# A decoder of two cross-attention layers: constants, warm products and last weights moved, and four engine orders rewritten

## What was changed

It does six things: the constants are written by GpSimd inside the one block, and their first readers wait for them; 12 more products on the constant tile stand between the first key projection and the first query projection; the last layer's weights have memory of their own and are loaded with the fifth group's; `all_ones` moves from the start to the middle; the last pair's last residual and store are made in two halves of columns; and the orders of all four engines are new.

```diff
 PE_ORDER = """
-    project_k:0.0 value_output project_q:0.0 transpose_k:0.0.0 project_k:0.1 project_q:0.1 context_project:0.0
+    project_k:0.0 on_constants:12 project_q:0.0 value_output transpose_k:0.0.0 transpose_k:0.0.1 project_k:0.1 project_q:0.1
...
-    output_project:13 attend:14 transpose_probs:15 output_project:14 attend:15 column_sums:0 column_sums:1
-    transpose_u:0 output_project:15 column_sums:2 column_sums:3 transpose_u:1 last_ffn:0 last_ffn:1
+    output_project:13 attend:14 column_sums:0 transpose_probs:15 column_sums:1 output_project:14 attend:15
+    column_sums:2 transpose_u:0 column_sums:3 output_project:15 last_ffn:0 transpose_u:1 last_ffn:1.0 last_ffn:1.1
 """
 DVE_ORDER = """
-    all_ones layer_stats:0 normalise:0 max_k:0.0 max_q:0.0 subtract_q:0.0 max_k:0.1 max_q:0.1 subtract_q:0.1
+    layer_stats:0 max_k:0.0 normalise:0 max_q:0.0 subtract_q:0.0 max_k:0.1 sum_q:0.0 reciprocal_q:0.0 layer_stats:1
...
-    f1_loaded = [(raw_kq[0][:, 0:HIDDEN], raw_kq[0][:, HIDDEN:2 * HIDDEN]),
...
-    f1_w = [w_kq[0][:, part, 0:HC * HIDDEN].rearrange("p (c n) -> p c n", c=HC) for part in range(2)]
+    f1_weights = [f1_loaded[:, c, :] for c in range(HC - 1)] + [sq[:]]
+    f1_low_parts = [f1_low_c[:, c, :] for c in range(HC - 1)] + [f1_low_last[:]]
+    f1_scales = [w_in[:].rearrange("p c n -> p (c n)")[:, 0:HIDDEN], w_out[:], yn[:], yT[:]]
+    f1_w = [[f1_high_c[:, c, :] for c in range(HC)], f1_low_parts]
...
+                if group == F1_GROUP:
+                    sp.wait_ge(S["zt_done"], HP)
+                    for c in range(HC):
+                        load_f1(c)
                 if group >= 2:
...
-                        if group == L1_KV and h == 0:
-
-                            sp.wait_ge(S["kq_low"], PIECES * L1_KV)
-                            for c in range(HC - 1):
-                                load_f1(c)
-            sp.wait_ge(S["wo_low"], PIECES * (L1_KV - 1) + PIECES // 2)
-            load_f1(HC - 1)
...
+            for n, (k, half) in enumerate(((0, None), (1, 0), (1, 1))):
+                sp.wait_ge(S["out_ready"], n + 1)
...
             pe.wait_ge(S["ones_ready"], 1)
-            for _ in range(WARM_PRODUCTS):
-                nc.tensor.matmul(gmp[:, 0:P], same_batch[:], same_batch[:], start=True, stop=True)
+
+            def on_constants(count):
+
+                for _ in range(count):
+                    nc.tensor.matmul(gmp[:, 0:P], same_batch[:], same_batch[:], start=True, stop=True)
+
+            on_constants(WARM_PRODUCTS)
...
+                if p == 0 and j == 0 and b == 0:
+                    pe.wait_ge(S["const_made"], 3)
...
         @block.gpsimd
         def _(pool):
+            nc.gpsimd.memset(ident[:], 0.0).then_inc(S["const_made"], 1)
...
+            pool.wait_ge(S["const_made"], 2)
+            nc.gpsimd.affine_select(out=ident[:], in_=ident[:], compare_op=ALU.not_equal, fill=1.0, base=0,
...
-        with nc.Block() as block:
-            @block.gpsimd
-            def _(pool):
-                nc.gpsimd.memset(consts[:, 0:LN_COL], -0.5)
...
```

More of the change, by code:

```diff
@@ L44 @@
 WARM_PRODUCTS = 15
-LAG = 3
+F1_GROUP = 5
 ATTENTION_STEPS = L1_KV * HP
@@ new lines @@
+    transpose_keys:3 transpose_queries:3 keys_values:5 attend:1 scores:3 transpose_keys:4 transpose_probs:2
+    transpose_queries:4 queries:5 output_project:1 transpose_keys:5 keys_values:6 scores:4 attend:2 queries:6
+    transpose_keys:6 keys_values:7 transpose_probs:3 transpose_queries:5 output_project:2 scores:5 transpose_probs:4
+    attend:3 transpose_keys:7 transpose_queries:6 queries:7 output_project:3 keys_values:8 attend:4 scores:6
+    transpose_queries:7 transpose_probs:5 queries:8 keys_values:9 scores:7 attend:5 output_project:4 queries:9
@@ new lines @@
+    transpose_keys:8 transpose_queries:8 keys_values:10 transpose_probs:6 output_project:5 queries:10
+    transpose_queries:9 transpose_keys:9 attend:6 scores:8 transpose_probs:7 keys_values:11 queries:11
+    transpose_keys:10 output_project:6 transpose_queries:10 scores:9 keys_values:12 attend:7 transpose_keys:11
+    transpose_queries:11 queries:12 transpose_probs:8 scores:10 output_project:7 keys_values:13 transpose_probs:9
+    scores:11 attend:8 transpose_queries:12 queries:13 transpose_keys:12 attend:9 transpose_probs:10
@@ L94 @@
[L94 to L103, removed]
@@ L124 @@
-    f1_high:3 u_high:0 u_high:1
+    exp_k:0.0.0 exp_k:0.0.1 scale_value_output copy_k:0.0.0 copy_k:0.0.1 exp_q:0.0 exp_k:0.1.0 exp_k:0.1.1
+    context_evacuate:0 copy_k:0.1.0 copy_k:0.1.1 exp_q:0.1 context_high context_keys:0 exp_k:0.2.0 exp_k:0.2.1
+    weights:2 exp_q:0.2 copy_q:0.0.0 context_evacuate:1 copy_q:0.0.1 exp_k:0.3.0 exp_k:0.3.1 copy_k:0.2.0
+    copy_k:0.2.1 exp_q:0.3 copy_q:0.1.0 copy_q:0.1.1 kq_high:0.0 copy_k:0.3.0 copy_k:0.3.1 kq_high:0.1 exp_k:1.0.0
+    exp_k:1.0.1 copy_q:0.2.0 context_keys:1 copy_q:0.2.1 copy_g:0 copy_k:1.0.0 copy_k:1.0.1 exp_k:1.1.0 copy_q:0.3.0
@@ new lines @@
+    exp_k:1.1.1 copy_q:0.3.1 kq_high:0.2 exp_k:1.2.0 exp_k:1.2.1 exp_q:1.0 square:0 store_output:0 weights:3
+    exp_q:1.1 copy_k:1.1.0 copy_k:1.1.1 exp_k:1.3.0 exp_k:1.3.1 kq_high:0.3 context_evacuate:2 copy_q:1.0.0
+    weights:4 copy_q:1.0.1 widen:0 exp_q:1.2 copy_k:1.2.0 copy_k:1.2.1 context_keys:2 copy_q:1.1.0 exp_q:1.3
+    copy_q:1.1.1 context_evacuate:3 weights:5 copy_k:1.3.0 copy_k:1.3.1 weights:6 copy_y:0 context_keys:3 copy_g:1
+    router_exp:0 copy_q:1.2.0 copy_q:1.2.1 copy_low:0 copy_q:1.3.0 copy_q:1.3.1 context_evacuate:4 square:1 z_high:0
@@ new lines @@
+    store_output:1 widen:1 context_keys:4 context_evacuate:5 copy_y:1 context_keys:5 weights:7 router_exp:1
+    copy_low:1 kq_high:1.0 kq_high:1.1 context_evacuate:6 square_queries:0 context_evacuate:7 wo_high:0.0 z_high:1
+    kq_high:1.2 evacuate:0 wo_high:0.1 kq_high:1.3 wo_high:0.2 wo_high:0.3 square_queries:1 evacuate:1
+    copy_queries:0 copy_keys:0 kq_high:2.0 kq_high:2.1 evacuate:2 exp_scores:0 square_queries:2 copy_keys:1
+    copy_queries:1 kq_high:2.2 context_keys:6 context_keys:7 copy_keys:2 evacuate:3 probs_high:0 wo_high:1.0
@@ L125 @@
+    copy_keys:13 evacuate:15 copy_queries:13 wo_high:6.1 wo_high:6.2 wo_high:6.3 attended_high:11 copy_queries:14
+    exp_scores:13 copy_keys:14 square_queries:15 probs_high:12 wo_high:7.0 attended_high:12 wo_high:7.1 wo_high:7.2
+    wo_high:7.3 probs_high:13 f1_high:2 copy_keys:15 exp_scores:14 copy_queries:15 attended_high:13 f1_high:3
+    probs_high:14 exp_scores:15 attended_high:14 probs_high:15 attended_high:15 u_high:0 u_high:1
 """
 POOL_ORDER = """
-    layer_rstd:0 context_root:0 normalise_q:0.0 normalise_q:0.1 weights:2 context_root:1 layer_rstd:1
@@ L138 @@
-    key_root:12 normalise_probs:9 query_root:12 key_root:13 normalise_probs:10 kq_low:7.0 kq_low:7.1 kq_low:7.2
-    query_root:13 key_root:14 normalise_probs:11 kq_low:7.3 normalise_probs:12 key_root:15 query_root:14
-    query_root:15 normalise_probs:13 normalise_probs:14 normalise_probs:15 f1_low:0 f1_low:1 f1_low:2 f1_low:3
-    u_root:0 u_root:1
+    layer_rstd:0 context_root:0 normalise_q:0.0 context_root:1 normalise_q:0.1 layer_rstd:1 normalise_q:0.2
+    weights:2 normalise_q:0.3 kq_low:0.0 kq_low:0.1 kq_low:0.2 normalise_q:1.0 weights:3 normalise_q:1.1
@@ new lines @@
+    inverse_norm:0 context_root:2 kq_low:0.3 weights:4 context_root:3 y_root:0 normalise_q:1.2 normalise_q:1.3
+    weights:5 weights:6 z_root:0 context_root:4 inverse_norm:1 context_root:5 y_root:1 weights:7 kq_low:1.0 z_root:1
+    context_root:6 context_root:7 query_root:0 kq_low:1.1 key_root:0 kq_low:1.2 kq_low:1.3 key_root:1 query_root:1
+    kq_low:2.0 key_root:2 normalise_probs:0 query_root:2 kq_low:2.1 kq_low:2.2 normalise_probs:1 query_root:3
+    key_root:3 kq_low:2.3 normalise_probs:2 key_root:4 query_root:4 kq_low:3.0 kq_low:3.1 kq_low:3.2 key_root:5
@@ new lines @@
+    query_root:5 kq_low:3.3 normalise_probs:3 key_root:6 kq_low:4.0 query_root:6 normalise_probs:4 key_root:7
+    kq_low:4.1 kq_low:4.2 kq_low:4.3 query_root:7 normalise_probs:5 kq_low:5.0 key_root:8 kq_low:5.1 query_root:8
+    key_root:9 kq_low:5.2 normalise_probs:6 kq_low:5.3 query_root:9 kq_low:6.0 key_root:10 normalise_probs:7
+    query_root:10 kq_low:6.1 kq_low:6.2 key_root:11 query_root:11 kq_low:6.3 normalise_probs:8 key_root:12
+    normalise_probs:9 f1_low:0 kq_low:7.0 query_root:12 normalise_probs:10 key_root:13 kq_low:7.1 query_root:13
@@ new lines @@
+    context_scale:1 reciprocal_q:0.2 max_k:1.0 sum_q:0.3 max_q:1.0 reciprocal_k:0 reciprocal_q:0.3 context_low
+    subtract_q:1.0 max_k:1.1 scale_mix:0 max_k:1.2 max_q:1.1 subtract_q:1.1 sum_q:1.0 reciprocal_q:1.0 max_k:1.3
+    sum_q:1.1 max_q:1.2 reciprocal_q:1.1 subtract_q:1.2 bound_sum:0 reciprocal_k:1 context_values:2 max_q:1.3
+    subtract_q:1.3 context_scale:2 sum_q:1.2 first_residual:0 context_values:3 normalise_y:0 sum_q:1.3
+    reciprocal_q:1.2 reciprocal_q:1.3 context_scale:3 router_logits:0 scale_low:0 scale_mix:1 second_residual:0
@@ new lines @@
```

(63 more changed lines are left out.)

196 lines of the change are left out of this document (72 added, 124 removed).

## The computation

```python
x = x + L0_xattn(layernorm(x), ctx)      # linear attention: softmax over head dims (q), over tokens (k)
x = x + L0_ffn(layernorm(x))             # 8 routed low-rank heads, rank 16
x = x + L1_xattn(layernorm(x), ctx)      # 32 query heads, 8 key/value heads of 128, RMS norm of q and k
W = (w_q - 128.0) * scales               # 512 x 512, scales by blocks of 32
x = x + x @ W.T                          # the last layer
```

## Where the time went without the edit

| what | value |
|---|---|
| time, median of 3 runs | 274.33 us |
| profiled execution: its span on the slowest core, core 7 | 273.6 us |
| spans of the 8 cores, 0 to 7 | 270.9, 272.0, 273.3, 270.9, 270.9, 272.4, 270.6, 273.6 us |
| mean granted clock of the 8 cores | 0.999, 0.999, 0.994, 1.000, 0.999, 1.000, 1.000, 0.994 |
| TensorE busy | 256.5 us (94%), 1716 instructions |
| VectorE, ScalarE, GpSimd busy | 176.7, 185.0, 163.1 us |
| TensorE busy in 9.2 to 15 us | 3.44 of 5.80 us, clock 1.00, transfers busy 1.01 |
| TensorE busy in 15 to 80 us | 64.2 of 65 us, clock 1.00 |
| TensorE busy in 80 to 120 us | 34.6 of 40 us, clock 1.00 |
| TensorE busy in 120 to 250 us | 129.4 of 130 us, clock 1.00 |
| TensorE busy in 250 to 263 us | 11.1 of 13 us, clock 0.87 |
| TensorE busy in 263 to 273.6 us | 7.4 of 10.6 us, clock 1.00 |

### Profiler output for the unedited kernel

One profiled execution on the slowest core, in us unless ns is written; L12 is line 12 of the kernel. 1 busy time (PEld: TensorE's weight loads), 2 busy tenths in 40 slices (PEclk: granted clock), 3 DMA queues, 4 the chain that ended last, 5 costly groups with the idle time before them and its releaser, 6 DMA issues. The chain is left out here.

```text
span 273.6 us, 5106 instructions; the slowest of 8 cores (270.6 to 273.6 us)
## 1 busy us (share of the span) xinstructions
PE 256.5 (94%) x1716; PEld 211.8 (77%) x1716; DVE 176.7 (65%) x331; ACT 185.0 (68%) x499; POOL 163.1 (60%) x178
## 2 busy tenths in 40 slices
PE   5789999999998888889999999999999999997995
PEld 5556775489948767778988898899899898896873
DVE  0397897949455455856585756754595484977654
ACT  2068889888855448898876857686858868566320
POOL 1104745675885539898696897677914874041460
PEclk9999999999999999999999999999999999999799
DMA  3979900000000650364356353253039022385002
GB/s 94 289 234 302 338 17 1 2 0 2 0 2 2 174 212 8 119 217 158 116 162 224 88 183 115 68 204 115 1 83 291 16 77 79 94 188 178 1 2 77
DMA packets 9529, 31.02 MB, mean 113 GB/s; under 512 B 1568, under 2 KB 1824, under 8 KB 9504
## 3 DMA queue, kind: packets, MB, share of 16 engines
q1 hardware_dynamic: 9216, 30.17, 35.4%
q10 hardware_dynamic: 288, 0.52, 0.7%
HBM read 30.17 MB, written 0.52 MB: 112 GB/s over the span
## 5 line engine op out<-in xcount | busy, mean ns | idle before, releaser
L1031 POOL TENSOR_TENSOR l_wkq<-raw_kq,l_wkq 128x768 fp32r<-128x768 f32 x32 | 60.8, 1911 | 4.1 <-ACT l_wkq L878 4.1
L1056 POOL TENSOR_TENSOR p_norm<-p_exp,prec 128x512 f32<-128x512 f32 x16 | 17.4, 1090 | 20.2 <-DVE prec L1299 14.5
L1385 PE MATMUL tqp<-l_wo,oT 128*128 128x512 f32 x64 | 26.6, 416 | 0.1
L878 ACT ACTIVATE l_wkq<-raw_kq 128x768 fp32r<-128x768 f32 x32 | 26.3, 847 | 0.2
L1385 PE MATMUL op<-l_wkq,latent_t 128*128 128x512 f32 x64 | 26.1, 408 | 0.2 <-DVE qs L1284 0.2
L1387 PE MATMUL tqp<-l_wo,oT 128*128 128x512 f32 x64 | 25.8, 403 | 0.0
L1386 PE MATMUL tqp<-l_wo,oT 128*128 128x512 f32 x64 | 25.8, 403 | 0.0
L1386 PE MATMUL op<-l_wkq,latent_t 128*128 128x512 f32 x64 | 25.2, 393 | 0.0
L1387 PE MATMUL op<-l_wkq,latent_t 128*128 128x512 f32 x64 | 25.2, 393 | 0.0
L933 ACT ACTIVATE p_exp<-kp,bias 128x128 f32<-128x128 f32 x64 | 22.6, 369 | 1.7 <-DVE bias L1292 1.2
L991 POOL TENSOR_TENSOR qn<-qn,qrec 128x1024 f32<-128x1024 f32 x8 | 15.1, 1902 | 9.9 <-DVE qrec L1137 9.9
(11 more groups left out here) (253 smaller groups left out, 791.2 us busy)
## 6 DMA issues: line engine op xcount, KB each, us to landing
raw_kq<-in_l_w SPq DMA_DIRECT2D x16, 768.0 KB, 5.8
raw_kv<-in_l_w SPq DMA_DIRECT2D x8, 512.0 KB, 14.5
obuf<-in_l_w SPq DMA_DIRECT2D x8, 512.0 KB, 4.3
raw_wo<-in_l_w SPq DMA_DIRECT2D x8, 512.0 KB, 5.0
raw_kq<-in_f_wq SPq DMA_DIRECT2D x3, 256.0 KB, 9.0
raw_kq<-in_f_sc SPq DMA_DIRECT2D x3, 256.0 KB, 9.7
cn<-in_ctx SPq DMA_DIRECT2D x2, 256.0 KB, 6.8
xres<-in_x SPq DMA_DIRECT2D x2, 256.0 KB, 7.7
```

What stands on the lines that cost most here:

```text
L878: nc.scalar.activation(kq(group, 0, q * KQ_PIECE, KQ_PIECE), raw_piece(raw_kq, q, KQ_PIECE), ACT.Copy).then_inc(S["kq_high"], 1)
L1031: nc.gpsimd.tensor_tensor(kq(group, 1, q * KQ_PIECE, KQ_PIECE), raw_piece(raw_kq, q, KQ_PIECE), plain(kq(group, 0, q * KQ_PIECE, KQ_PIECE) ...
L1056: nc.gpsimd.tensor_tensor(pn[:], pe_[:], spread(prec[:], P), ALU.mult).then_inc(S["p_normed"], 1)
L1385: nc.tensor.matmul(out, stationary[0], moving[0], start=first, stop=False)
```

## Expected

TensorE was taken to bound the kernel, busy 256.5 of 273.6 us. Start +1.4, end -1.8 - 1.2 - 0.4 gave -2.0; with 1.0 for the new orders, 274.3 - 3.0 = 271.3 us, range 267.8 to 274.6.

## On the chip

Slower: a run takes 1.2% more time than it did.

The changed kernel takes 278.32 us (median of 4 runs, 277.03 to 279.70) where the kernel before takes 274.28: a ratio of 1.0116, 95% interval 1.0064 to 1.0168. It is slower by 1.2%, and was forecast 1% faster. Executions in which a whole die ran at a lower clock than the other are left out of the times and ratios here.

What follows compares the result with a forecast made beforehand.

Steps and rivals of the forecast that it cites:

- the gain of 1.0 us given to the new orders between 80 and 120 us: Middle of the kernel: TensorE idles 5.4 us between 80 and 120 us, of which the new orders win 1.0.
- Start: Up to the first query projection: constants block dropped, twelve products added, 2.8 us of them new; together about 1.4 us later.
- The 1.3 us for the dropped block: At the start: without the block for the constants, everything that follows comes about 1.3 us earlier.
- the rate of the fifteen: At the start: fifteen products took 6.52 us, so the twelve new ones at the same cost take 5.2 us.
- They buy no clock here: At the start: the clock was already 1.00 in all of this stretch, so the twelve products gain no clock.
- End: Last probabilities: column sums fill the wait, 1.8 us less idle; clock kept, worth 1.2; halved residual and store, 0.4.
- The halved residual and store: At the end: making the last residual and store in halves saves some 0.4 us.
- The way to the other side: Products' 5.2 us all on the path, new 1 us wait, end wait kept: 276.8 us; slower by over 1%, chance 0.10.
- filled waits: At the start: 2.4 us of the twelve products fill existing TensorE waits (0.92, 0.73 and 0.72 us).

## Looking back

### Why the prediction was wrong

**Main cause.** The changed kernel took 278.32 us (ratio 1.0116, 1.0064 to 1.0168), not the forecast 271.3, because the new orders of ScalarE and GpSimd put splits of the second weight group, which wait for a transfer, ahead of short steps which TensorE needs at the handover from the routed layer to the attention. ScalarE waited 1.7 to 3.2 us for that transfer on the eight cores, TensorE then 0.7 to 2.2 us for the normalised second pair and 2.9 us for the scaled first queries (0.8 and 0.9 us before), and during or right behind the second of these waits its clock fell to half on every core. The handover, from the routed layer's first product for the second pair to the first scores, took 22.7 us instead of 18.6 on average; all other stages together became 1.8 us shorter. With the handover's orders put back it took 19.9 us and the ratio was 1.0030. With the orders left and TensorE's waits filled with products that nobody reads it took 21.1 us, and the ratio was 1.0034. So of the 4.1 us about 2.5 were the wait and 1.6 the lowered clock; on the slowest core, which lost its clock twice or for longer, the clock weighs more.

That these splits are the main cause, two runs show. Put ahead in the kernel before, with nothing else of the change, they made its handover 23.0 us on average and the ratio 1.0206 (1.0152 to 1.0260). And with the orders of the changed kernel but without the twelve products, the weights landed in time on three cores, which took 18.7 to 19.2 us for the handover, and late on five, which took 22.7 to 23.7. The three splits are not all of it: put behind again alone they brought the handover from 22.7 to 21.6 us. ScalarE's split of the second pair's operand and TensorE's own order, put back with them, gave 1.7 us more and kept the clock, and 1.3 us stay with other parts of the new orders. What TensorE's own order costs was not measured apart.

**The failing step: the gain of 1.0 us given to the new orders between 80 and 120 us.** They took 4.1 us there, which is 5.1 of the 7.0 us that the forecast missed. I had counted the idle time of the kernel before (5.4 us) as something to win, and not compared what stands ahead of what in the new lists. The trace of before had what was needed: on its slowest core ScalarE squared the first queries at 96.85 us, and the weights' transfer landed only at 98.9 us, 4 us ahead of the first split; GpSimd took the root of the second pair 0.08 us after its moments. A split moved ahead of either step could not start before that landing, and would hold the step up.

**A second place of the same kind, not foreseen.** The last weight group's splits on ScalarE were put ahead of the exponentials of attention step 10. Their transfer landed in time on some cores and not on others: one core issued it at 200.9 us and split from 206.2 without waiting; the slowest issued it at 202.7 and had it at 211.1, and its TensorE waited 2.36 us and lost the clock again:

```profile
211.06 0.85 ACT L879 ACTIVATE l_wkq<-raw_kq 128x768 fp32r<-128x768 f32 x1 [3.13 <-DMA raw_kq<-in_l_w]
```

```profile
214.66 1.43 PE L641 MATMUL kp<-kT_last,l_qT 128*128 128x128 f32 x8 [2.36 <-ACT p_exp L934]
```

Its stage from the first scores to the last product took 161.2 us, where undisturbed cores took 156.8, so that this place made it the slowest of the eight. With both places repaired the ratio was 0.9992 (0.9951 to 1.0034).

**Start: forecast 1.4 us later (its own terms give 1.5), measured 0.4 us earlier** (first query projection, mean of the cores). The 1.3 us for the dropped block were right: the first load is issued at 0.74 instead of 2.08 us. The twelve products were mis-sized: 5.2 us forecast at the rate of the fifteen at the start, 2.94 measured. The fifteen take 0.21 us per instruction, the twelve 0.12. The Trainium skill, "TensorE: Matmul & The Clock Gate", Part 1, says of the clock that "the default state is throttled, and activity releases the throttle". The durations agree with that: on every core of the changed kernel instructions of the fifteen start 0.21 us apart up to a point between 5 and 8 us, and 0.11 behind it, though the page prints a clock of 1.00 for the whole start. So the rate of the fifteen was mostly that of the half clock, and the twelve ran at the full one. The net cost of the products, 0.9 us, was measured by leaving them out.

**"They buy no clock here": wrong on some cores.** The forecast looked at the slowest core alone. Another core of the kernel before, with 273.3 us the second slowest, lost its clock at 12.5 us, behind waits of 2.02 and 0.93 us; its TensorE, and its busy times, clock (0.57) and transfers in 12 to 16 us:

```profile
12.45 2.08 PE L402 MATMUL qp<-l_wq,xn 64*128 64x512 f32 x4 [0.93 <-DVE xn L1093]
```

```profile
12.00:16.00 4.00, 3.55 (x10) 1.71 (x12) 2.84 (x4) 1.69 (x5) 0.00 (x0) 0.57 0.96 281
```

No core of the changed kernel lost it there. With the twelve products left out and the handover repaired, three of eight cores fell to half the clock near 11 us and lost 1.4 us; left out alone, one core of eight did.

**End: forecast 3.4 us won, measured about 3.0 on the core that was slowest before and 1.9 on the others.** The mechanism held, and the size on the slowest core nearly; on the others, which waited at most 0.8 us for their last probabilities before, it was smaller. The wait of 1.84 us for the last probabilities is gone, column sums stand in it, and the clock no longer falls there; from the first scores to the end of the span it was 162.5 us (slowest core) or 161.4 before, and is 159.5 on the undisturbed cores now. The halved residual and store gave 0.6 instead of 0.4.

**The way to the other side was named with the wrong reason.** The 276.8 us given for it were to come from 5.2 us of products and a new wait of 1 us. Measured were waits of 3.6 to 5.1 us together where 1.7 stood before, and a fall of the clock. The sum also took 2.4 us off for filled waits while it let all 5.2 us land; without that it gives 279.2. The range ended at 274.6 us: it left no room for an order that costs on every core.

**What stays open.** The kernel with both places repaired has cores at 272 to 273 us, when the gains of start and end would give 270. Its stages say where the rest is: 1.3 us in the handover (waits of 0.4, 1.5, 0.7 and 1.5 us against 0.8, 0.9 and 1.2 before), and 2.4 us between the first scores and the last product (159.2 us, where undisturbed cores of the changed kernel take 156.8). Why was not taken further. What the twelve products are worth in the time was not settled.

### What to carry to other kernels

In an engine that works off a list, a step that waits for a transfer also delays every short step behind it. Before trusting a new order, look for such a step moved ahead of a small reduction, root or scaling that TensorE waits for, and compare with when the transfer lands on the slowest core, not on the mean one. A wait of TensorE has two prices: its length, and what the lowered clock costs behind it. The second was 1.6 of 4.1 us here on average, and can be tested by itself, by filling the wait with products that nobody reads. A half repair moves the wait to the next step in the list: move the high and the low split of a weight together, and look at the trace before judging the theory.

### What the runs showed of the hardware

- The clock fell to half at pairs of short waits. In the changed kernel it did on every core at waits of 0.7 to 2.2 and 2.9 us with 0.7 us of transposes between them. At single waits of 1.84 us (before, slowest core), 1.9 and 2.4 us it did on some cores, and at 0.8, 0.9 and 1.2 us with products between them on none. The length alone does not decide: where all eight cores waited 2.04 us for scaled queries (the second group's splits put back, and of the last group's ScalarE's alone), it fell on four and stayed on four. Behind a fall, the 128x256 products of the slowest core started 0.21 us apart, where 0.12 us is usual. The lines are from 216 us:

```profile
216.10 0.41 PE L1399 MATMUL qp<-pT,v_last 128*128 128x256 f32 x1
216.31 0.41 PE L1400 MATMUL qp<-pT,v_last 128*128 128x256 f32 x1
```

- A core that lost its clock lost more than the half clock. Where the clock fell, the mean over the span went down by 0.006 at a time, which is 1.7 us of 275, but with the twelve products left out the cores ended at 268 us with clock 1.00 and, on average over all executions, at 272.1 with 0.994, 274.2 with 0.987 and 275.3 with 0.981: the waits that bring the fall come with it.
- Products on constants that nobody reads hold the clock: 14 of them, about 3.3 us, kept it at 1.00 through the handover on all eight cores of the profiled execution.
- The first half of the last group's weights (768 KB) became usable 5.3 us after issue or less on one core and 8.4 us after on another in the same execution. The slowest core sets the time, so the later figure is the one to plan with.
